# Mixture-of-experts block on one core: first expert tiles may load before the last scatters, one shared gate/up block moves behind the expert loop

### What is the reference?

```python
def _L0_ffn_ref(x, router_w, shared_gate, shared_up, shared_down, w_gate, w_up, w_down):
    I, E, TOPK = 352, 8, 2
    flat = x.reshape(-1, Hs)                      # 2048 tokens of 512
    g = flat @ shared_gate.T
    u = flat @ shared_up.T
    shared_out = jax.nn.sigmoid(g) * u @ shared_down.T
    weights = jax.nn.softmax(flat @ router_w.T, axis=-1)
    top_w, top_idx = jax.lax.top_k(weights, TOPK)
    comb = jnp.zeros_like(weights).at[jnp.arange(N)[:, None], top_idx].add(top_w)
    xb, wg, wu, wd = (v.astype(jnp.bfloat16) for v in (flat, w_gate, w_up, w_down))
    he = jax.nn.sigmoid(jnp.einsum('nh,eih->nei', xb, wg)) * jnp.einsum('nh,eih->nei', xb, wu)
    de = jnp.einsum('nei,ehi->neh', he, wd)
    routed = (comb.astype(jnp.bfloat16)[:, :, None] * de).astype(jnp.float32).sum(axis=1)
    return x + shared_out.reshape(Bs, Ss, Hs) + routed.reshape(Bs, Ss, Hs)

x = x + jnp.tanh(g_xattn[0]) * _L0_xattn_ref(_layernorm(x), ctx_1024, Wq, bq, Wk, bk)
x = x + jnp.tanh(g_ffn[0]) * _L0_ffn_ref(_layernorm(x), ...)
```

### What does the change do?

The first four tile loads no longer wait for all scatters. A new table (`tables_first`, `late_i`) holds for each of them its row and, times 2^15, a 1 or a 2: the value that the semaphore `all_rows` must have. It is 1 from the start of the kernel and becomes 2 when batch 3's scatters have landed; 2 is asked where the tile takes in a row of batch 3. The scatter takes its weight without a copy by GpSimd. The block `wide_shared(last_b, 2, ...)` and its sigmoid and product stand behind the expert loop; batch 2's fourth down product stands behind the transpose of tile 0; batch 3's down products are cut into a first part (two of three row blocks) and a last third, and stand between the routed sums. VectorE's tables and shared sums are put in between the first tiles' work. The placing of tiles in SBUF is left out here, as are a few lines that only follow from it.

```diff
--- before.py
+++ after.py
@@ -59,9 +59,11 @@
     SLOTS = 4
     NQ = (NE + 2) // SLOTS + 1
     last_b = NB - 1
+    LATE = 1 << 15
+    assert E * REG + P <= LATE
     HOT = 7
     ORDER = [IT - 1] + list(range(IT - 1))
-    Z_BANK = [4, 5, 2, 3]
+    Z_BANK = [2, 3, 4, 5]
     DOWN_BANK = [6, 7, 0, 1]
     LAST_K = IT - 1
 
...
@@ -223,11 +234,15 @@
             return {(last_b, 0): IT * last_b, (last_b - 1, 2): IT * last_b + 1}.get((b, c), IT * b + c + 1)
 
         def gate_bank(b, c):
+            if b == last_b and c == 2:
+                return bank[4]
             if b == last_b:
                 return bank[2 if c == 1 else 0]
             return bank[0 if c == 1 else 2]
 
         def up_bank(b, c):
+            if b == last_b and c == 2:
+                return bank[5]
             return bank[1 if c == 1 or (b == last_b - 1 and c == 2) else 3]
 
         def down_bank(b, j):
...
@@ -294,8 +309,10 @@
                 load_x(b)
 
             sp.wait_ge(s["padout"], 16 * (E + 1))
-            sp.wait_ge(s["scat"], 16 * TOP * TT)
-            sp.wait_ge(s["tabs"], 1)
+            sp.wait_ge(s["scat"], 16 * TOP * LT * last_b)
+            sp.wait_ge(s["rowsb"], NB)
+            sp.wait_ge(s["rowsb2"], NB)
+            sp.wait_ge(s["late"], 1)
             sp.wait_ge(s["t2"], TT)
 
             def load_tile(u, slot_, free):
@@ -305,7 +322,12 @@
                 sp.dma_start(xt[:, slot_, :], xg[bass.ds(row, P), :]).then_inc(s_xl[slot_], 16)
 
             for r in range(SLOTS):
-                load_tile(r, r, None)
+                both = sp.value_load(late_i[0:1, r:r + 1], min_val=LATE, max_val=3 * LATE - 1)
+                sp.wait_ge(s["all_rows"], both // LATE)
+                row = nc.s_assert_within(both % LATE, 0, E * REG, skip_runtime_bounds_check_because="a row of xg by the table")
+                sp.dma_start(xt[:, r, :], xg[bass.ds(row, P), :]).then_inc(s_xl[r], 16)
+            sp.wait_ge(s["all_rows"], 2)
+            sp.wait_ge(s["tabs"], 1)
             for u in range(SLOTS, NE):
                 load_tile(u, u % SLOTS, u - SLOTS + 1)
 
@@ -321,7 +343,7 @@
 
             for b in range(last_b):
                 load_za(b)
-            sp.wait_ge(s["cgu"], NE)
+            sp.wait_ge(s["ch"], NE)
             load_za(last_b)
             sp.wait_ge(s["cy"], NE)
             for r in range(SLOTS):
@@ -363,11 +385,14 @@
             iota(fill_at[:], [[P, TT]], 0)
             iota(tile_no[:], [[1, SLOTS * NQ]], 0)
             iota(tile_row[:], [[P, NE]], P)
+            iota(tile_row_late[:], [[P, SLOTS]], P + LATE)
+            nc.gpsimd.memset(look[:, 2, E - 1:E], 0.0).then_inc(s["const"], 1)
             nc.gpsimd.memset(etab[:], 0.0).then_inc(s["const"], 1)
             nc.gpsimd.memset(reset[:, :, 1:LT], 1.0).then_inc(s["const"], 1)
             nc.gpsimd.memset(reset[:, :, 0:1], 0.0).then_inc(s["const"], 1)
 
             nc.gpsimd.memset(padr[:], 0).then_inc(s["padrows"], 1)
+            nc.gpsimd.memset(mark[:], 0.0).then_inc(s["all_rows"], 1)
 
             chain = [0]
 
@@ -433,14 +458,13 @@
             def scatter(b, c):
 
                 pool.wait_ge(s["order"], TOP * (b + 1))
-                pool.wait_ge(s["placed"], b + 1)
+                pool.wait_ge(s["placed"], TOP * b + c + 1)
                 pool.wait_ge(s["weight"], b + 1)
-                link(nc.gpsimd.tensor_copy(lnb[c][:].bitcast(F32)[:, :, WT], cwg[:, c, :]))
                 pool.wait_ge(s[("rowsb", "rowsb2")[c]], b + 1)
                 for j in range(LT):
                     nc.gpsimd.indirect_dma_start(
                         out=xg, out_offset=bass.IndirectOffsetOnAxis(ap=slot[:, c, j:j + 1], axis=0),
-                        in_=lnb[c][:, j, :], in_offset=None).then_inc(s["scat"], 16)
+                        in_=lnb[c][:, j, :], in_offset=None).then_inc(s["scat" if b < last_b else "scat_end"], 16)
 
             def rows_copy(b):
                 pool.wait_ge(s["ln2"], LT * (b + 1))
@@ -456,6 +480,8 @@
                 if b == 0:
                     down_low()
                     pool.wait_ge(s["padout"], 16 * (E + 1))
+                if b == 0:
+                    pool.wait_ge(s["placed"], TOP)
                 x_low(b + 1)
                 if b == 0:
                     factor1(1)
@@ -484,6 +510,8 @@
             rows_copy(last_b)
             scatter(last_b, 0)
             scatter(last_b, 1)
+            pool.wait_ge(s["scat_end"], 16 * TOP * LT)
+            nc.gpsimd.memset(mark[:], 0.0).then_inc(s["all_rows"], 1)
 
             def send(u, r):
                 pool.wait_ge(s["yev"], u + 1)
...
@@ -618,7 +646,7 @@
             def wide_free(b, c, half_):
                 n = IT * b + c
                 if b == last_b and c == 2:
-                    pe.wait_ge(*((s["sigd"], IT * b + 1) if half_ == 0 else (s["hid"], IT * b + 1)))
+                    pe.wait_ge(*((s["xev"], NE) if half_ == 0 else (s["cev"], NE)))
                 elif b == last_b and c == 1:
                     pe.wait_ge(*((s["sigd"], IT * b) if half_ == 0 else (s["hid"], IT * b)))
                 elif b == last_b:
@@ -758,7 +786,7 @@
             rank(last_b)
             wide_shared(last_b, 1, 0)
             wide_shared(last_b, 1, 1)
-            for j in range(LT):
+            for j in range(LT - 1):
                 down(b, j)
 
             def experts(q):
@@ -774,8 +802,6 @@
                 mm.then_inc(s["cxt"], 1)
 
             def wide(u, v, e):
-                if u == 1:
-                    pe.wait_ge(s["hid"], IT * NB)
                 pe.wait_ge(s["xev"], u + 1)
                 at_least(pe, s["ch"], u - 1)
                 for half_ in range(2):
@@ -792,8 +818,8 @@
                 mm.then_inc(s["ct"], 1)
 
             def narrow(u, v, e):
-                if u == 0:
-                    pe.wait_ge(s["shared"], LT * last_b)
+                if u < 2:
+                    pe.wait_ge(s["shared"], LT * last_b - 1 + u)
                 pe.wait_ge(s["cev"], u + 1)
                 at_least(pe, s["yev"], u - 1)
                 for k in range(IT):
@@ -805,7 +831,12 @@
                 u = SLOTS * q + r
                 if 2 <= u <= NE + 1:
                     turn_hidden(u - 2, r % 2)
-                if u >= 3:
+                if u in (2, 3):
+                    wide(u, r % 2, ids[r + SLOTS - 1])
+                    narrow(u - 2, r % 2, ids[r + 1])
+                    rows_in(u + 1, (r + 1) % SLOTS, q + 1 if r == SLOTS - 1 else q)
+                    return
+                if u >= 5:
                     narrow(u - 3, (r - 3) % 2, ids[r])
                 if u + 1 < NE:
                     rows_in(u + 1, (r + 1) % SLOTS, q + 1 if r == SLOTS - 1 else q)
@@ -814,12 +845,9 @@
 
             pe.wait_ge(s["lgshift"], 2 * NB)
             pe.wait_ge(s["place"], NB)
-            wide_shared(last_b, 2, 0)
-            wide_shared(last_b, 2, 1, range(0, 2))
             rows_in(0, 0, 0)
-            wide_shared(last_b, 2, 1, range(2, NT))
+            down(b, LT - 1)
             pe.wait_ge(s["hid"], IT * last_b + 2)
-            pe.wait_ge(s["sigd"], IT * NB)
             pe.wait_ge(s["packed"], 1)
             pe.wait_ge(s["wgu_in"], 16 * KP)
             pe.wait_ge(s["wgu2_in"], 16 * (NT - KP))
@@ -839,6 +867,10 @@
                 pe.wait_ge(s_za[t // LT], 16)
                 pe.wait_ge(s_zb[t // 2], 16)
                 at_least(pe, s["comb"], t - len(Z_BANK) + 1)
+                if t == 2:
+                    pe.wait_ge(s["sigd"], IT * NB)
+                if t == 3:
+                    pe.wait_ge(s["hid"], IT * NB)
                 dst = bank[Z_BANK[t % len(Z_BANK)]]
                 pe.matmul(dst[:, :], identb[:], za[:, t, :], start=True, stop=False)
                 pe.matmul(dst[:, :], identb[:], zb[:, t, :], start=False, stop=True).then_inc(s["zsum"], 1)
@@ -851,11 +883,24 @@
                 pe.matmul(dst[:, :], identb[:], za[:, t, :], start=False, stop=False)
                 pe.matmul(dst[:, :], identb[:], zb[:, t, :], start=False, stop=True).then_inc(s["dm"], 1)
 
-            for j in (2, 3, 0, 1):
-                down(last_b, j)
-            for t in range(LT * last_b):
+            wide_shared(last_b, 2, 0)
+            wide_shared(last_b, 2, 1)
+            down(last_b, 0, (0, 1))
+            down(last_b, 1, (0, 1))
+            for t in range(4):
                 routed(t)
-            for j in range(LT):
+            down(last_b, 2, (0, 1))
+            for t in range(4, 7):
+                routed(t)
+            down(last_b, 3, (0, 1))
+            for t in range(7, 10):
+                routed(t)
+            down(last_b, 0, (2,))
+            for t in range(10, LT * last_b):
+                routed(t)
+            routed_last(0)
+            for j in range(1, LT):
+                down(last_b, j, (2,))
                 routed_last(j)
 
         @block.scalar
...
@@ -1050,8 +1095,6 @@
             gate_shared(last_b, 1)
             hidden_high(last_b, 0)
             hidden_high(last_b, 1)
```

(134 more changed lines are left out.)

### What does the profiler show before the change?

The page is one execution under the profiler, slowest core; times in us unless marked ns, Lnnn a source line. Parts: engine busy times, 40 slices in busy tenths (PEclk is TensorE's granted clock), DMA queues, the critical chain, the costliest instruction groups (busy, mean ns, idle before and its releaser), DMA issues.

```text
span 309.6 us, 5665 instructions
## 1 busy us (share of the span) xinstructions
PE 292.8 (95%) x1605; PEld 208.4 (67%) x1605; DVE 212.1 (69%) x575; ACT 131.4 (42%) x237; POOL 141.7 (46%) x167
## 2 busy tenths in 40 slices
PE   8889995999999999999999999899999999999991
PEld 3567674888867787787887787566666666665730
DVE  0796989468944658776883887567777676776094
ACT  2690584930665842733724732243333433333000
POOL 3629855384750285392279073033443434434200
PEclk9999997899999999999999999999999999999997
DMA  6999998221007011005975992334434343349598
GB/s 197 400 287 220 249 238 226 113 71 68 2 8 264 0 70 68 0 0 71 210 164 112 207 192 75 104 100 118 122 105 133 109 123 119 104 91 314 171 384 333
DMA packets 30508, 46.01 MB, mean 149 GB/s; under 512 B 2896, under 2 KB 20048, under 8 KB 30480
## 3 DMA queue, kind: packets, MB, share of 16 engines
q1 hardware_dynamic: 19904, 27.66, 29.3%
q0 software_dynamic: 10432, 17.99, 24.9%
q10 hardware_dynamic: 144, 0.00, 0.0%
HBM read 39.58 MB, written 14.72 MB: 175 GB/s over the span
## 4 chain that ended last, share of the span: by engine, by line
PE 66%; DVE 12%; issue 8%; POOL 7%; DMA 3%; ACT 2%; SPq 0%; DVEq 0%; POOLq 0%
PE bank L783 15%; PE bank L506 10%; PE bank L507 10%; PE bank L508 10%; PE bank L800 8%; POOL xg L441 5%; PE bank L773 3%; PE bank L501 3%; PE bank L791 2%; DVE st L1088 2%; DVE ra L1179 1%; PE bank L520 1%; PE bank L530 1%; DMA cx<-ctxT 1%; DVE nmx L1107 1%
## 5 line engine op out<-in xcount | busy, mean ns | idle before, releaser
L490 POOL DMA_INDIRECT z<-ysb,dest x39 | 37.5, 961 | 61.9 <-DVE ysb L1442 61.5
L1059 ACT ACTIVATE sigc<-bank 128x352 f32<-128x352 f32 x39 | 18.1, 464 | 53.9 <-issue 39.0
L1437 DVE TENSOR_TENSOR hrow<-sigc,bank 128x352 bf16<-128x352 f32 x39 | 20.3, 521 | 24.0 <-issue 18.0
L441 POOL DMA_INDIRECT xg<-lnb,slot x32 | 31.8, 994 | 9.9 <-issue 7.6
L783 PE MATMUL bank<-wgu_lo,xTb 128*128 x156 | 36.0, 313 | 0.0
L783 PE MATMUL bank<-wgu_hi,xTb 128*128 x156 | 36.0, 312 | 0.0
L800 PE MATMUL bank<-wd_sb,hTb 128*128 (+1 forms) x117 | 31.8, 381 | 0.0
L506 PE MATMUL bank<-lnT_hi,sgu_lo 128*128 128x512 f32 (+2 forms) x72 | 31.0, 431 | 0.5 <-DVE lnT_lo L1153 0.5
L1442 DVE TENSOR_SCALAR ysb<-bank,wt 128x512 bf16<-128x512 f32 x39 | 29.1, 746 | 0.9 <-PE bank L800 0.8
L507 PE MATMUL bank<-lnT_lo,sgu_hi 128*128 128x512 f32 (+2 forms) x72 | 29.2, 405 | 0.0
L508 PE MATMUL bank<-lnT_hi,sgu_hi 128*128 128x512 f32 (+2 forms) x72 | 29.1, 404 | 0.0
(11 more groups left out here) (201 smaller groups left out, 646.3 us busy)
## 6 DMA issues: line engine op xcount, KB each, us to landing
xt<-xg SPq DMA_DIRECT2D x39, 129.0 KB
xT_raw<-xT SPq DMA_DIRECT2D x4, 1024.0 KB, 7.3
acc<-x SPq DMA_DIRECT2D x4, 1024.0 KB, 10.0
out<-acc SPq DMA_DIRECT2D x16, 256.0 KB, 3.5
wgu_lo<-wguT POOLq DMA_DIRECT2D x2, 1408.0 KB, 16.1
wgu_hi<-wguT POOLq DMA_DIRECT2D x2, 1408.0 KB, 13.4
wd_sb<-wdT POOLq DMA_DIRECT2D x2, 1024.0 KB
za<-z SPq DMA_DIRECT2D x4, 512.0 KB, 5.8
```

What stands on the lines that cost most here:

```text
L441: nc.gpsimd.indirect_dma_start(out=xg, out_offset=bass.IndirectOffsetOnAxis(ap=slot[:, c, j:j + 1], axis=0), in_=lnb[c][:, j, :], in_offse ...
L490: nc.gpsimd.indirect_dma_start(out=z, out_offset=bass.IndirectOffsetOnAxis(ap=dest[:, u:u + 1], axis=0), in_=ysb[:, r, :], in_offset=None) ...
L1059: act.activation(sigc[:, v, :], bank[2 * v][:, 0:I], ACT.Sigmoid).then_inc(s["csig"], 1)
L1437: V.tensor_tensor(hrow[:, v, 0:I], sigc[:, v, :], bank[2 * v + 1][:, 0:I], ALU.mult).then_inc(s["ch"], 1)
```

### How long did it take before?

| What | us |
|---|---|
| Median of 3 runs (311.49 to 312.13) | 312.1 |
| Profiled execution: time, span | 311.35, 309.6 |
| TensorE matmuls busy | 292.8 (95% of the span) |
| VectorE, ScalarE, GpSimd busy | 212.1, 131.4, 141.7 |
| Float32 matmuls of batch 3's down products: starts at 286.54, 286.77, 287.00, 287.24, ... 293.97 (33 of them) | 0.232 apart |
| Matmuls of the routed sums (bf16, 128x512): starts at 294.65, 294.87, 295.08, 295.30 | 0.216 apart |
| VectorE: last operation of the counts (`tables_tiles`) that the first tiles' rows need starts at 179.78; one such small operation | 0.17 to 0.20 |
| End of the loop's last matmuls on the chain that ended last | 285.99 |
| Store of `out`, issue to landing, median | 3.5 |

### Faster or slower?

New time over old: 0.9857, so faster.

The changed kernel takes 307.69 us (median of 4 runs, 306.56 to 309.42) where the kernel before takes 311.88 us (4 runs, 311.49 to 312.13): ratio 0.9857, 95% interval 0.9827 to 0.9887, or 4.2 us less. The profiled execution has 307.49 us with a span of 305.7 us.

The account below looks back on a forecast made before the run. TensorE was taken to bound from batch 3's last blocks to the loop's end, then VectorE, with TensorE bounding the interleaved sums after the change. Sum: -5.5 + 2.3 = -3.2 us, a little less with stalls: 309.1 us, range 307.7 to 311.1.

Parts of the forecast that it names:

- what lies ahead of the last batch: Before batch 3's last blocks: the prediction started at those blocks and gave no term for anything earlier.
- the tile can come early: Before the expert loop: tile 0's load lands near 186, while TensorE is through three down products at about 187.
- three tiles did without the last scatters: At the loop's start: tiles 0 to 2 probably early; tile 3 waits for the scatters, landing near 193.
- the crowding at the loop's start: Around tiles 3 and 4: VectorE's tables, evictions and shared sums together cost TensorE about 1 us.
- 5.6 moved: Before the loop: 24 matmuls of gate/up block 2, one every 0.232 us, 5.6 us, leave that stretch.
- 1.0 saved: At the loop's start: TensorE's 1.0 us wait for the first tile goes.
- what is given back behind the loop: Loop end to last sum: 21.8 us instead of 19.5, as TensorE bounds the interleaved sums; 2.3 us return.
- the last store: At the kernel's end: the last output store, some 3.5 us, stays.

### Why was the prediction right in direction and missed the size?

**The main cause.** Two things made the kernel 4.2 us faster. The first is the early loads: the first tiles are loaded before the last scatters have landed, so that the expert loop starts 6.8 us earlier (196.23 to 189.45) with one gate/up block moved behind it. They are worth most: with all four loads put back behind the scatters the kernel took 313.35 us (ratio 1.002, 0.9992 to 1.0047), against 0.9857 for the whole change, so the moved block gains nothing without them. What they would bring with the block left ahead of the loop was not run; TensorE waited 1.0 us for the first tile there. The second is one wait in batch 0 that the prediction left out of its sum: alone in the kernel before it brought 312.41 to 310.59 us (ratio 0.993, 0.9905 to 0.9955), and the whole change without it took 309.47 us, close to the 309.1 us forecast.

**The step that failed: what lies ahead of the last batch.** The prediction began at batch 3's last blocks and took everything ahead of them as unchanged, without a reason; that term was not nothing but 1.8 us. The change makes GpSimd's 4.59 us subtraction in batch 0 wait until the router's places are made. Before, it ran from 44.44 to 49.03, and a VectorE product of two SBUF tiles of 128x32, begun at 45.72, took 3.37 us instead of 0.19 and ended with it. TensorE waited 3.2 us for the router's choice; its granted clock then stood at 0.50, the lower of its two levels (1.2 of 2.4 GHz), from 50 to 55 us and at 0.82 from 55 to 60. With the subtraction moved to 51.99 the product takes 0.19 us, the clock stays at 1.00 there, and batch 2's down products start at 179.10 instead of 180.78; without that one wait they start at 181.11. That the wait in batch 0 is a cause is shown by the two runs; how its 1.8 us divide between TensorE's wait and the low clock is not. The Trainium skill, page "SBUF — State Buffer", section "SBUF: two separate sides", says that VectorE and GpSimd share a port pair as "an exclusive lock, not a bandwidth split", and that this also holds for a VectorE operation with two SBUF inputs against a GpSimd operation that reads SBUF. By that rule the product waits for the subtraction's end, and the trace agrees: 49.09 against 49.03.

**Right: the tile can come early.** It was to land near 186, ahead of TensorE's turn at 187; its transposes ran at 185.28 with TensorE waiting for no load. SyncE issued tile 1 at 185.09 and tile 2 at 188.01, both ahead of GpSimd's mark at 188.10, so three tiles did without the last scatters, as guessed. With tile 0 alone loaded early the kernel took 311.19 us (ratio 0.9951, 0.9921 to 0.9981), as TensorE waited 3.5 us for tile 1.

**Mis-sized: the crowding at the loop's start.** The loop's end was to come 5.1 to 5.8 us earlier; beyond the 1.7 us of batch 0 it came 3.2 us earlier (285.64 to 280.78, less 1.7). TensorE waited 2.7 us in all for `xTb`, VectorE's copy of the transposed rows, where 1 us was allowed. 1.4 us of it follow a stall that no row of before shows: VectorE stood 2.2 us for the signal of transposes that had run. The other waits, 0.7 and 0.6 us around tiles 3 and 4, are the crowding foreseen. Some 0.7 us of the shortfall (5.6 moved plus 1.0 saved less 2.7 waited makes 3.9, not 3.2) show as no wait; 0.4 us of them go in the loop itself, where the lead falls from 5.3 us at tile 4 (204.67 to 199.39) to 4.9 us at its end.

**Right: what is given back behind the loop.** From the first float32 matmul behind the loop to the last sum it took 22.1 us (280.78 to 302.84), where before it took 19.8 (285.64 to 305.47): 2.2 us more, and 2.3 was the estimate. TensorE bounds the sums there, and VectorE waits 0.4 us between them. With all down products put ahead of the sums, the last sum ended at 306.18 instead of 302.84 and the kernel took 309.93 us.

**Missed, and open: the last store.** It was to stay; the time from the last sum to the end of the span fell from 4.1 to 2.9 us. It is 2.9 us also with the sums crowded as before, so their spacing is not the cause. It is not a fixed length either: 3.7 us with all first loads behind the scatters, where the end of the kernel is as changed, and 4.7 us in the kernel before with the wait in batch 0 added. What sets it is open. It made up for half of the 2.3 us lost at the loop's start. The part that was reckoned brought 2.2 us by the two profiles (3.2 less 2.2 plus 1.2) and 2.9 us by the medians without the wait in batch 0, where 3.0 were forecast. That it came so near with two of its terms off is luck.

### What carries over to other kernels?

Read every hunk of a diff against the trace, also those far from the stage that the change is about: here a single wait 130 us ahead of it brought 1.8 of 4.2 us. Look for an operation whose longest instance is many times its usual (3.37 against 0.19 us) and see what GpSimd does at that time; moving the long one behind a short chain on which TensorE waits can pay, though here TensorE got new waits of 0.57, 1.34 and 0.45 us for the 3.2 us that it lost. Where matmuls move behind a loop in which another engine set the end, spread them between that engine's steps, and count what is given back when TensorE becomes the bound there.

### What did the runs show that was not expected?

In every kernel that loads tile 0 beside the scatters, VectorE took up tile 0's transposes some 2.8 us after they ran, having stood 2.2 us: at 188.19 after 185.28 in the changed kernel, at 188.63 after 185.77 with only tile 0 early, and likewise (2.2 us) without the wait in batch 0 and with the sums last. With the loads behind the scatters the step took 0.7 us:

```profile
190.03 0.59 PE L801 MATMUL bank<-identb,xt 128*128 128x128 bf16 x4 [5.44 <-DMA xt<-xg]
...
190.72 0.15 DVE L1475 COPY dest<-xt 128x1 uint32<-128x1 uint32 x1 [5.56 <-PE bank L801]
```

The profile names no releaser but "remote" for the late ones. It is not the loading of tiles 1 to 3, since it stays without it. Nor is it the end of the scatters: without the wait in batch 0 VectorE went on at 190.11, and GpSimd's mark that they had landed came at 190.49. In these kernels VectorE went on 0.7 to 0.8 us after the last matmul of the down product behind the transposes had started (187.42 in the changed kernel), so the signal may have come only with that product's end; against this, with the loads behind the scatters the same product stands there and the step took 0.7 us. What holds the signal back is open.

A wait of TensorE can cost more than its length: after the 5.4 us wait, with the first loads behind the scatters, its granted clock was 0.50 from 190 to 195 us, and the matmuls of the fourth down product ran 0.43 us apart there (192.22, 192.65, and so on), where they ran 0.23 us apart before.
